# An attention and mixture-of-experts layer: causal masks moved from TensorE to VectorE, the attention loop written out, the division moved to the fold

## The chip, the cores and the metric

One core of one Trainium2 chip. The time is device microseconds of one execution, the median of three runs. Engines are named as in the profile: PE is TensorE, DVE VectorE, ACT ScalarE, POOL GpSimd, SP SyncE (it only issues DMAs here).

## The reference

The input x has 4096 tokens of 512 features. Two branches on its normalised form are added to it:

```python
xn = layernorm(x)
out = x + attention(xn) + (xn + experts(r) + shared(r))   # r = w_norm * rmsnorm(xn)

# attention: 16 heads of 32, causal, ALiBi
s = q @ k.T / sqrt(32) + slope[h] * (key - query)
s[key > query] = -inf
attention = (softmax(s) @ v) @ wo + bo

# experts: softmax router over 32, the 4 best, at most 256 tokens an expert,
#          (silu(r @ w_gate) * (r @ w_up)) @ w_down, summed by router weight
# shared:  the same form with 1408 columns, times sigmoid(r @ w_shared_gate)
```

Everything is float32.

## The kernel before

Six phases run one after the other, each a block with one instruction stream per engine and semaphores between them: projection (q, k, v, router logits), routing, the shared expert, attention, the 32 experts, and the output (out-projection, gather of expert rows, sum). To keep float32 accuracy on the fast matmul form, q and k are split in a high and a low part; a score matmul contracts 3 x 32 rows of these and two rows of ALiBi bias.

Attention works unit by unit. A unit u is one head's block of 512 queries (j = u % 8 is the block); it has 2j + 2 pairs of key tiles of 128. An order written out by `attention_plan` is walked by every engine, each doing its part of a step:

- `max`: TensorE computes scores with queries on partitions, up to 512 keys wide, into one of three PSUM slots `at_ps_a` (line 905). VectorE reduces them to a maximum (line 796). When a unit's pieces are done VectorE makes the negative maxima `at_neg_max` (line 802).
- `turn`: TensorE transposes these into a row (line 915), VectorE splits it in two parts (lines 809, 811), SyncE writes it by DMA as two more rows of q (line 852).
- `score`: TensorE computes the scores again, now with keys on partitions and the maximum taken off by the two extra rows (line 924), in one of three slots `at_ps_b`. ScalarE takes the exponential (line 729). GpSimd adds the two tiles of a pair (line 765, `at_both`), except where j = 0.
- `burst`: TensorE multiplies up to four pairs by v (line 946) and sums them by a matmul with ones (line 952), four key tiles beside each other in four column groups.
- `out` and `comb`: ScalarE copies both sums out of PSUM (lines 736, 738); TensorE folds the four groups of the values (line 964), VectorE copies the result (line 817), and SyncE stores it (line 865). The four groups of exponential sums are stored as they are (line 858).

Causal masks: a diagonal tile gets a second matmul of a bfloat16 identity with a table of -1e30, accumulated on the scores: line 909 for maxima, line 928 for scores.

The plan covers two heads, 16 units, and is the body of a loop: 7 passes by `Fori`, and once more written out without the parts for a next pass. Each head's q, k and v are loaded whole by eight DMAs. Maxima of the first four units run ahead of the loop, and 20 pairs ahead in it.

Afterwards the expert phase loads all exponential sums, adds and inverts them on VectorE (lines 1605, 1607) and stores them; the output phase spreads each inverse over 32 rows by a matmul (line 1847) and multiplies (line 1792) before the split in two parts (lines 1748, 1782) and the out-projection (line 1863).

Of the kernel before, what the change touches and what calls it, by code (L numbers as in the profile page):

```python
# [15 lines left out]
P = 128  # L16
# [507 lines left out]
AHEAD = 2  # L524
WRAP = 4
TURN_LEAD = 3
TURN_LAG = 3
GROUP = 4
BEHIND = 2
P_SLOTS = 8  # L530
A_SLOTS = 3

# [6 lines left out]
def numbered(steps, base):  # L539

    out, n = [], 0
    for step in steps:
        if step[0] in ("max", "turn", "comb"):
            step = (step[0], step[1], (base + n, n % A_SLOTS, n == 0), *step[2:])
            n += 1
        out.append(step)
    return out, n


def attention_plan():  # L550

    n_u, stream, turn = 2 * NB, [], None
    for u in range(n_u):
        j = u % NB
        since = 0
# [8 lines left out]
        turn = ("turn", u)  # L564
        if u in (WRAP - 1, n_u - 1):
            stream.append(turn)
            turn = None
    ahead = 1 + stream.index(("turn", WRAP - 1))
    before = [("load", 0, 0)] + stream[:ahead]
    queue = stream[ahead:]  # L570
    queue += [(s[0], s[1] + n_u, *s[2:]) for s in stream[:ahead]]
    n_max = sum(s[0] == "max" for s in stream)
    starts, n = [], 0
    for u in range(n_u):
        starts.append(n)
        n += 2 * (u % NB) + 2
    N_P = n

    plan = [("load", 1, 0)]
    done = 0  # L580

    def maxima(pair, half):
        nonlocal done
        while queue:
            u = queue[0][1]
            due = u < n_u and starts[u] - TURN_LEAD <= pair
            if done > n_max * (pair + 0.5 * half) / (N_P - AHEAD) and not due:
# [7 lines left out]
    windows, outs, combs = [], [], []  # L595
    burst_of = {}

    def burst():
# [7 lines left out]
        if p0 + n == 2 * (u % NB) + 2:  # L606
            outs.append(("out", u, n_v))
        n_v += 1

    def out():  # L610
        while outs:
# [3 lines left out]
            if step[1] == NB - 1:  # L615
                plan.append(("load", 0, 1))

    for u in range(n_u):
        pairs = 2 * (u % NB) + 2
        for p in range(pairs):  # L620
# [6 lines left out]
            if windows and windows[-1][0] == u and windows[-1][3] < GROUP and windows[-1][2] + windows[-1][3] == p:  # L627
# [4 lines left out]
            if len(windows) > 1 and windows[-1][3] == min(BEHIND, GROUP):  # L632
                burst()
    while windows:
        maxima(pair, 0)
        burst()
        pair += GROUP
    maxima(2 * pair, 0)
    out()
    plan.append(("comb", combs.pop(0)))  # L640
    assert not combs and pair >= N_P
    last = [s for s in plan if s[1] < n_u and s != ("load", 0, 1)]
    before, n_before = numbered(before, 0)
    plan, N_A = numbered(plan, n_before)
    last, _ = numbered(last, n_before)
    return before, plan, last, N_A, b, N_P, n_v, burst_of


def attention_phase(nc, t, kept):
# [3 lines left out]
    before, plan, last_plan, N_A, N_B, N_P, N_V, burst_of = attention_plan()  # L653
    N_U = 2 * NB
    R_MAX = 3 * HD + 2
    R_ALL = R_MAX + 2
    with ctx:
# [6 lines left out]
        neg_max = sb("at_neg_max", [P, TB])  # L664
        max_row = sb("at_max_row", [TB, 2, 2, P], F32R)
        o_sb = sb("at_o", [P, 2, BLK])
        s_sb = sb("at_s", [P, 2, BLK])
        z_sb = sb("at_z", [P, 2, P])
        mask_q = sb("at_mask_q", [P, P], BF16)
        mask_k = sb("at_mask_k", [P, TB * P], BF16)  # L670
        ident_b = sb("at_ident_b", [P, P], BF16)
        mask_f = sb("at_mask_f", [P, (1 + TB) * P])
# [11 lines left out]
        loaded = [sem(f"at_loaded{i}") for i in range(2)]  # L684
        v_loaded = [sem(f"at_v_loaded{i}") for i in range(2)]
        head_done = [sem(f"at_head_done{i}") for i in range(2)]
# [7 lines left out]
        both_done = sem("at_both_done")  # L694
        v_done = sem("at_v_done")
# [1277 lines left out]
```

## Time and profile before

| | us |
|---|---|
| median of 3 runs | 4468.61 (4468.34 to 4482.43) |
| profiled execution, its own time | 4471.12 |
| its span | 4469.3 |
| projection and routing | 0 to 487 |
| shared expert | 487 to 1217 |
| attention | 1217 to 3677 |
| experts | 3677 to 4243 |
| output | 4243 to 4469 |

Over the whole span TensorE is busy 3933.3 us (88%), VectorE 2528.0 (57%), GpSimd 2172.4 (49%), ScalarE 1673.4 (37%). A matmul's end is modelled and overlaps the next one's start, so TensorE's share is read from start to start, in the order of time, rather than from the sum of durations. A row in order of time has the start, the time of the piece, engine, line, operation, out<-in, the count that was merged into it and, in brackets, the idle time ahead of it and what ended that.

### The profile page before, as it was taken

The page shows a single profiled execution, that of the slowest core. Times are in us where ns is not written, and L with a number is a line of the kernel's source. Part 1 is how long each engine was busy: PE and PEld are TensorE (multiplying, and loading weights), DVE is VectorE, ACT ScalarE, POOL GpSimd, SP SyncE. Part 2 cuts the span into 40 slices and gives each one's busy share as a digit, 9 for nine tenths or more (in the row PEclk, how much of TensorE's full clock was granted, in tenths as well). Part 3 has the DMA queues.
Part 4 walks back from the last instruction along what each step waited for, and adds up shares of the span by engine and source line. Part 5 has one row for each costly group of instructions (what it writes and reads, how often), then busy time and mean ns, then how long its engine had stood idle before and what let it go on. Part 6 is the DMA issues. An engine that isn't in the chain of part 4 may idle for free. (4 is left out here: it accounts for less than half of the span.)

```text
span 4469.3 us, 75350 instructions
## 1 busy us (share of the span) xinstructions
PE 3933.3 (88%) x22091; PEld 2459.9 (55%) x22116; DVE 2528.0 (57%) x4395; ACT 1673.4 (37%) x3115; POOL 2172.4 (49%) x1979
## 2 busy tenths in 40 slices
PE   5995599999888998898899988988989987888787
PEld 4774488888744444444444444444444437877644
DVE  6766422222275655565566555655656636777666
ACT  1112000000035555555555555555555543433310
POOL 4434455000035655565555555655555655555465
PEclk9998799999979999999999999999999998999988
DMA  5575211111021011101110110111011006665487
GB/s 183 215 259 207 64 38 67 48 38 38 28 64 39 5 40 39 38 6 39 40 36 8 40 39 8 36 39 39 5 39 39 6 6 210 201 199 190 146 287 235
DMA packets 197182, 369.22 MB, mean 83 GB/s; under 512 B 40448, under 2 KB 107264, under 8 KB 191616
## 3 DMA queue, kind: packets, MB, share of 16 engines
q1 hardware_dynamic: 160224, 284.11, 20.7%
q0 software_dynamic: 19456, 50.42, 3.7%
q10 hardware_dynamic: 17120, 30.09, 2.1%
q8 instruction: 180, 2.95, 0.3%
q14 instruction: 202, 1.65, 0.1%
HBM read 245.16 MB, written 119.37 MB: 82 GB/s over the span
## 5 line engine op out<-in xcount | busy, mean ns | idle before, releaser
L765 POOL TENSOR_TENSOR at_both<-at_ex 128x512 f32<-128x512 f32 x1120 | 1349.9, 1233 | 1095.2 <-ACT at_ex L729 1092.4
L796 DVE TENSOR_REDUCE at_part_max<-at_ps_a 128x1 f32<-128x512 f32 (+3 forms) x2304 | 1338.6, 637 | 574.0 <-PE at_ps_a L905 430.9
L729 ACT ACTIVATE at_ex<-at_ps_b 128x512 f32<-128x512 f32 (+1 forms) x2304 | 1173.0, 597 | 716.5 <-PE at_ps_b L924 498.4
L924 PE MATMUL at_ps_b<-at_q,at_k 100*128 100x512 f32 (+1 forms) x2304 | 985.2, 430 | 101.7 <-ACT at_ex L729 74.1
L905 PE MATMUL at_ps_a<-at_k,at_q 98*128 98x512 f32 (+3 forms) x2304 | 971.2, 425 | 36.9 <-DMA at_k<-scratch_alibi_s 26.4
L924 PEld LDWEIGHTS at_ps_b<-at_q,at_k 100*128 100x128 f32 x2304 | 450.3, 196 | 396.9 <-issue 207.3
L946 PE MATMUL at_ps_o<-at_ex,at_v 128*32 128x512 f32 (+1 forms) x4608 | 576.8, 596 | 60.5 <-POOL at_both L765 56.9
L905 PEld LDWEIGHTS at_ps_a<-at_k,at_q 98*128 98x128 f32 x2304 | 455.5, 198 | 174.0 <-DVE at_part_max L796 99.2
L1305 PE MATMUL sh_ps_h<-sh_fT,kept_shared_in 128*128 128x512 f32 x2112 | 495.0, 391 | 23.8 <-DMA sh_fT<-scratch_fT_part 23.8
L1305 PEld LDWEIGHTS sh_ps_h<-sh_fT,kept_shared_in 128*128 128x128 f32 x2112 | 398.1, 189 | 107.2 <-DMA sh_fT<-scratch_fT_part 24.7
L1257 DVE TENSOR_TENSOR sh_hid<-sh_ps_h,sh_gate 128x512 f32<-128x512 f32 x88 | 60.9, 692 | 538.9 <-ACT sh_gate L1238 538.9
L952 PE MATMUL at_ps_s<-at_both,at_ones 128*32 128x512 f32 x2240 | 341.9, 582 | 0.0
L1238 ACT ACTIVATE sh_gate<-sh_ps_h 128x512 f32<-128x512 f32 x88 | 52.7, 598 | 666.3 <-PE sh_ps_h L1305 666.3
L946 PEld LDWEIGHTS at_ps_o<-at_ex,at_v 128*32 128x32 f32 x4608 | 120.8, 111 | 311.6 <-issue 205.0
L1641 PE MATMUL ex_ps_h<-ex_xT,ex_w_in 128*128 128x256 f32 (+1 forms) x2304 | 282.2, 283 | 6.9 <-POOL ex_w_in L1464 5.6
L1641 PEld LDWEIGHTS ex_ps_h<-ex_xT,ex_w_in 128*128 128x128 f32 (+1 forms) x2304 | 281.2, 182 | 10.6 <-issue 6.0
L1464 POOL TENSOR_TENSOR ex_w_in<-ex_raw_in,ex_w_in 128x1408 fp32r<-128x1408 f32 x64 | 205.4, 3227 | 162.8 <-DVE ex_w_in L1556 162.8
L817 DVE COPY at_z<-at_ps_a 128x128 f32<-128x128 f32 x128 | 37.3, 291 | 384.0 <-PE at_ps_a L964 384.0
L1317 PE MATMUL sh_ps_y<-kept_shared_out,sh_hid_part 128*128 128x512 f32 x1056 | 253.7, 389 | 0.0
L1653 PE MATMUL ex_ps_y<-ex_w_out,ex_hid_part 128*128 128x512 f32 (+1 forms) x576 | 165.1, 436 | 67.3 <-DVE ex_hid_part L1592 67.3
L1317 PEld LDWEIGHTS sh_ps_y<-kept_shared_out,sh_hid_part 128*128 128x128 f32 x1056 | 198.3, 188 | 41.3 <-DVE sh_hid_part L1263 0.3
L749 POOL MEMSET at_q<- 4x4096 f32 x1 | 3.5, 3506 | 435.9 <-POOLq L1178 435.9
(170 smaller groups left out, 3940.8 us busy)
## 6 DMA issues: line engine op xcount, KB each, us to landing
at_q<-scratch_q_part SPq DMA_DIRECT2D x48, 512.0 KB
at_k<-scratch_k_part SPq DMA_DIRECT2D x48, 512.0 KB
ex_raw_in<-in_w_gate SPq DMA_DIRECT2D x32, 704.0 KB, 4.4
ex_raw_in<-in_w_up SPq DMA_DIRECT2D x32, 704.0 KB, 6.3
scratch_fT_part<-pr_fT SPq DMA_DIRECT2D x8, 2048.0 KB, 17.8
scratch_q_part<-pr_qk_part SPq DMA_DIRECT2D x16, 1024.0 KB, 5.3
scratch_k_part<-pr_qk_part SPq DMA_DIRECT2D x16, 1024.0 KB, 8.6
sh_fT<-scratch_fT_part SPq DMA_DIRECT2D x8, 2048.0 KB, 8.7
```

Source lines behind the costliest of these rows:

```text
L729: act.activation(ex[:, pair % P_SLOTS, b % 2, c0:], ps_b[b % 3][:, c0:], ACT.Exp).then_inc(b_free, 1)
L765: pool.tensor_tensor(both[:, s, c0:], ex[:, s, 0, c0:], ex[:, s, 1, c0:], ALU.add).then_inc(both_done, 1)
L796: dve.reduce_max(part_max[:, i % TB, k0 // MAXW:k0 // MAXW + 1], ps_a[slot][:, 0:width], AX.X).then_inc(a_free, 1)
L905: mm = pe.matmul(bank[:, 0:width], q[g][0:R_MAX, i * P:(i + 1) * P], k[g][0:R_MAX, k0:k0 + width], start=True, stop=not diagonal)
L924: mm = pe.matmul(ps_b[b % 3][:, c0:], k[g][0:R_ALL, kt * P:(kt + 1) * P], q[g][0:R_ALL, j * BLK + c0:(j + 1) * BLK], start=True, stop=r < 0)
L946: pe.matmul(ps_o[y * HD:(y + 1) * HD, c0:], v[g][:, kt, :], ex[:, s, kt % 2, c0:], start=kt < TB, stop=kt >= TB * j)
L952: mm = pe.matmul(ps_s[y * HD:(y + 1) * HD, c0:], ones[:, :], both[:, s, c0:], start=p < TB, stop=p >= 2 * j + 2 - TB)
L1305: mm = pe.matmul(ps_h[n % 2][:, g], w_in[:, j, g, c, f * P:(f + 1) * P], fT[:, s, i, c], start=c == 0 and x == 0, stop=c == KC - 1 and x == 2)
L1317: mm = pe.matmul(ps_y[:, k], hid_part[:, n % 2, i, k * P:(k + 1) * P], w_out[:, j, f], start=f == 0 and x == 0, stop=f == FC - 1 and x == 2)
L1464: pool.tensor_tensor(w_in[:, i, 1, g], raw_in[:, i, g], as_f32(w_in[:, i, 0, g]), ALU.subtract).then_inc(in_lo, 1)
L1641: mm = pe.matmul(ps_h[n % 2][0:FP[f], g], w_in[:, i, b, g, c, f * P:f * P + FP[f]], xT[:, a, c], start=c == 0 and m == 0, stop=c == KC - 1 ...
L1653: mm = pe.matmul(ps_y[:, s], hid_part[0:FP[f], a, f, s * P:(s + 1) * P], w_out[0:FP[f], i, b, f], start=f == 0 and m == 0, stop=f == FC - ...
```

## The change

- The loop over passes goes. The plan covers all 128 units and is written out for each engine with constant waits. Maxima keep a lead of 20 pairs to the end of the program.
- Loads come in pieces of 512 columns, eight DMAs each; the first two heads' 16 pieces stand at the start, the others one after every second burst. A load waits for the load before last.
- A turn is placed 5 pieces behind its unit's last (3 before), at the latest 3 pairs ahead of its unit; a burst comes 3 pairs behind its last pair (2 before).
- No mask matmul is left. On the diagonal tiles of the scores VectorE writes -1e30 over the masked part of PSUM by a predicated copy, and ScalarE waits for it. The diagonal pieces of the maxima are masked and reduced by one `tensor_tensor_reduce`.
- The fold takes both sums. VectorE inverts the folded exponential sums and multiplies, in the place of the copy. Storing, adding, inverting and spreading the sums in later phases goes.
- ScalarE's copy at `out` no longer waits for the store of the unit before last; VectorE's multiply does.

```diff
-TURN_LAG = 3
+TURN_LAG = 5
-BEHIND = 2
+BEHIND = 3
+N_U = H * NB
...
+    plan = [("load", h, c) for h in range(2) for c in range(NB)] + stream[:ahead]
...
+        if loads and n_v % 2:
+            plan.append(("load", *loads.pop(0), n_v))
...
-            if len(windows) > 1 and windows[-1][3] == min(BEHIND, GROUP):
+            if windows[0][1] + windows[0][3] + BEHIND == pair:
                 burst()
...
+                        act.wait_ge(b_done, b + 1)
+                        if kt >= TB * (u % NB):
+                            act.wait_ge(causal_done, TB * u + kt - TB * (u % NB) + 1)
...
-                            act.wait_ge(z_stored[u % 2], it * Z_STORE * NB + Z_STORE * (u // 2) + Z_STORE)
                             act.activation(o_sb[:, u % 2], ps_o[:, :], ACT.Copy).then_inc(o_free, 1)
-                            act.wait_ge(s_stored[u % 2], it * 16 * NB + 16 * (u // 2) + 16)
...
+                    if step[0] == "score" and step[3] >= TB * (step[1] % NB):
+                        _, u, b, kt, c0 = step
+                        w = (kt - TB * (u % NB) + 1) * P - c0
+                        causal = mask_f[:, MAXW + TB * P - w:]
+                        dve.wait_ge(b_done, b + 1)
+                        dve.copy_predicated(ps_b[b % 3][:, c0:c0 + w], causal.bitcast(I32), causal).then_inc(causal_done, 1)
...
+                        if k0 + width == P * (i + 1):
+                            dve.tensor_tensor_reduce(masked[:, i % TB, 0:width], ps_a[a % A_SLOTS][:, 0:width],
+                                                     mask_f[:, MAXW - width:MAXW], 1.0, MASKED, ALU.add, ALU.max,
+                                                     accum_out=part).then_inc(a_free, 1)
+                        else:
+                            dve.reduce_max(part, ps_a[a % A_SLOTS][:, 0:width], AX.X).then_inc(a_free, 1)
...
+                        dve.reciprocal(inv[:, u % 2], ps_a[a % A_SLOTS][:, P:2 * P]).then_inc(inv_done, 1)
+                        dve.wait_ge(inv_done, u + 1)
+                        if u >= 2:
+                            dve.wait_ge(z_stored[u % 2], 16 * TB * (u // 2))
+                        dve.tensor_tensor(z_sb[:, u % 2], ps_a[a % A_SLOTS][:, 0:P], inv[:, u % 2],
+                                          ALU.mult).then_inc(a_free, 1)
...
-                            diagonal = k0 + width == P * (i + 1)
-                            if diagonal:
-                                mm = pe.matmul(bank[:, width - P:width], ident_b[:, :], mask_q[:, :],
-                                               start=False, stop=True)
-                            if r >= 0:
-                                w = (r + 1) * P - c0
-                                mm = pe.matmul(ps_b[b % 3][:, c0:c0 + w], ident_b[:, :], mask_k[:, TB * P - w:],
-                                               start=False, stop=True)
+                        for n, src in enumerate((o_sb, s_sb)):
                             for y in range(TB):
+                                mm = pe.matmul(bank[y * HD:(y + 1) * HD, n * P:(n + 1) * P], fold[:, :],
+                                               src[:, u % 2, y * P:(y + 1) * P], start=True, stop=True)
...
-                pe.wait_ge(z_made, b * KC + c + 2 * KC - 1)
-                pe.matmul(ps_i[c % 2][:, :], spread[:, c].rearrange("p g d -> p (g d)"), inv_rows[:, bass.ds(b * BLK, BLK)],
-                          start=True, stop=True).then_inc(i_done, 1)
-                dve.tensor_tensor(z[:, c % 2], att[:, i, c], ps_i[c % 2][:, :], ALU.mult).then_inc(z_made, 1)
+                act.activation(z_part[:, i, 0, c], att[:, i, c], ACT.Copy).then_inc(z_hi, 1)
```

VectorE at a fold inside attention, before. `at_z` is the folded result, `at_part_max` the maxima of the pieces:

```order
L792 REGISTER_ALU
L796 TENSOR_REDUCE at_part_max<-at_ps_a 128x1 [waits at_a_done]
L815 REGISTER_ALU
L816 REGISTER_ALU [waits at_a_done]
L817 COPY at_z<-at_ps_a 128x128 [waits at_z_stored0]
L792 REGISTER_ALU
L796 TENSOR_REDUCE at_part_max<-at_ps_a 128x1 [waits at_a_done]
```

VectorE at a fold that falls among the diagonal tiles, after; `at_ps_b` is a score tile and `at_inv` the inverse of the sums:

```order
L768 COPY_PREDICATED at_ps_b<-at_mask_f 128x128 [waits at_b_done]
L783 TENSOR_REDUCE at_part_max<-at_ps_a 128x1 [waits at_a_done]
L768 COPY_PREDICATED at_ps_b<-at_mask_f 128x256 [waits at_b_done]
L779 ISA at_masked,at_part_max<-at_ps_a,at_mask_f 128x256 [waits at_a_done]
L779 ISA at_part_max 128x1
L805 RECIPROCAL at_inv<-at_ps_a 128x128 [waits at_a_done]
L809 TENSOR_TENSOR at_z<-at_ps_a,at_inv 128x128 [waits at_z_stored1,at_inv_done]
L768 COPY_PREDICATED at_ps_b<-at_mask_f 128x384 [waits at_b_done]
L783 TENSOR_REDUCE at_part_max<-at_ps_a 128x1 [waits at_a_done]
```

One copy became a reciprocal and a multiply, a diagonal maximum two instructions, and a predicated copy stands ahead of the maximum at each diagonal score.

SyncE at the start of attention, before. `at_q`, `at_k`, `at_v` are the operands of a head, `at_max_row` the maxima:

```order
L840 DMA at_q<-scratch_q_part 32x4096 x3
L840 DMA at_k<-scratch_k_part 32x4096 x3
L845 DMA at_k<-scratch_alibi_s 2x4096 [waits at_ones_dve]
L846 DMA at_v<-scratch_v 128x1024
L852 DMA at_q<-at_max_row 1x4x128 [waits at_a_free]
L852 DMA at_q<-at_max_row 1x4x128
```

The same place after, the last of 16 pieces and the first row of maxima:

```order
L826 DMA at_q<-scratch_q_part 32x512 [waits at_loaded1_1]
L826 DMA at_q<-scratch_q_part 32x512 x2
L826 DMA at_k<-scratch_k_part 32x512 x3
L830 DMA at_k<-scratch_alibi_s 2x512
L831 DMA at_v<-scratch_v 128x128
L847 DMA at_q<-at_max_row 1x4x128 [waits at_ones_done,at_a_free]
L847 DMA at_q<-at_max_row 1x4x128
```

Eight DMAs stood ahead of the first row of maxima, and now there are 128.

## Rows read from the trace of the kernel before

**Rows 1.** Head of the page, the execution as a whole

```profile
span 4469.3 us, 75350 instructions
```

**Rows 2.** Busy time by stretch (us): length, then busy and count of each engine, granted clock

```profile
1243.00:3677.00 2434.00, 2231.90 (x13732) 1080.28 (x13756) 1452.31 (x2815) 1306.71 (x2567) 1349.95 (x1120) 0.96 0.13 28
...
1744.00:1760.00 16.00, 15.86 (x83) 7.83 (x83) 9.46 (x18) 8.57 (x19) 8.51 (x8) 0.82 0.03 7
...
1866.00:1886.00 20.00, 12.93 (x66) 5.89 (x70) 5.22 (x10) 7.71 (x14) 2.92 (x3) 0.74 0.25 55
```

**Rows 3.** TensorE in order of time (start us, us), without and with masks

```profile
1703.16 0.40 PE L924 MATMUL at_ps_b<-at_q,at_k 100*128 100x512 f32 x1
...
1703.63 0.40 PE L924 MATMUL at_ps_b<-at_q,at_k 100*128 100x512 f32 x1
...
1710.40 0.39 PE L924 MATMUL at_ps_b<-at_q,at_k 100*128 100x512 f32 x1
...
1710.99 0.28 PE L924 MATMUL at_ps_b<-at_q,at_k 100*128 100x256 f32 x1
```

**Rows 4.** VectorE in order of time, in brackets idle time before and its releaser

```profile
1703.36 4.47 DVE L796 TENSOR_REDUCE at_part_max<-at_ps_a 128x1 f32<-128x512 f32 x8 [2.50 <-PE at_ps_a L905]
...
1798.32 0.29 DVE L817 COPY at_z<-at_ps_a 128x128 f32<-128x128 f32 x1 [1.64 <-PE at_ps_a L964]
```

**Rows 5.** Instruction groups by shape (busy us, mean ns), and two reciprocals by line

```profile
L796 DVE TENSOR_REDUCE at_part_max<-at_ps_a 128x1 f32<-128x512 f32 x1920 | 1218.9, 682 | 498.5 <-PE at_ps_a L905 430.9 <-PE at_ps_a L909 60.5
...
L796 DVE TENSOR_REDUCE at_part_max<-at_ps_a 128x1 f32<-128x128 f32 x128 | 35.3, 276 | 5.8 <-PE at_ps_a L909 5.4
...
L1100 DVE RECIPROCAL ro_one<-ro_one x1: 353/353/353, 418.5 to 418.5; 128x32 f32<-128x32 f32 x1
...
L1607 DVE RECIPROCAL ex_inv<-ex_sums x1: 3352/3352/3352, 4199.4 to 4199.4; 128x512 f32<-128x512 f32 x1
```

**Rows 6.** Expert stage, VectorE line 1590 (min/median/max ns), then VectorE and GpSimd in time

```profile
L1590 DVE CAST ex_hid_part<-ex_hid x96: 289/294/3991, 3709.2 to 4229.1; 128x256 fp32r<-128x256 f32 x64, 96x256 fp32r<-96x256 f32 x32
...
3809.84 3.09 DVE L1590 CAST ex_hid_part<-ex_hid 128x256 fp32r<-128x256 f32 x1
3812.96 3.28 DVE L1592 TENSOR_TENSOR ex_hid_part<-ex_hid,ex_hid_part 128x256 fp32r<-128x256 f32 x1
...
3809.56 6.40 POOL L1464 TENSOR_TENSOR ex_w_in<-ex_raw_in,ex_w_in 128x1408 fp32r<-128x1408 f32 x2 [5.30 <-DVE ex_w_in L1556]
```

**Rows 7.** Waits in attention (us in total, times, longest), then TensorE in order of time

```profile
ACT at_o L736 <- DMA scratch_att_v<-at_z: 89.5, 7, 13.4
...
1573.36 0.79 PE L924 MATMUL at_ps_b<-at_q,at_k 100*128 100x512 f32 x1 [3.51 <-issue]
...
1743.20 0.80 PE L924 MATMUL at_ps_b<-at_q,at_k 100*128 100x512 f32 x1 [10.58 <-ACT at_ex L729]
...
1878.55 0.79 PE L924 MATMUL at_ps_b<-at_q,at_k 100*128 100x512 f32 x1 [3.93 <-issue]
```

**Rows 8.** Start of attention: SyncE issuing loads, TensorE at the first score

```profile
1224.69 1.29 SPq L840 DMA_DIRECT2D at_q<-scratch_q_part  x3
...
1269.42 0.79 PE L924 MATMUL at_ps_b<-at_q,at_k 100*128 100x512 f32 x1
```

**Rows 9.** One output block in the chain that ended last; SyncE ahead of that stage

```profile
4284.34 5.33 PE ou_ps_z L1863 x12
...
4290.53 1.05 PE ou_ps_i L1847 x2
...
4309.13 0.76 DVE ou_acc L1818
...
4310.04 0.70 DVE ou_z_part L1782
...
4310.97 0.79 PE ou_ps_z L1863
...
4238.54 0.32 SPq L1438 DMA_DIRECT2D kept_inv_rows<-scratch_att_inv  x1
```

More of the change, by code:

```diff
@@ L568, in attention_plan @@
     ahead = 1 + stream.index(("turn", WRAP - 1))
-    before = [("load", 0, 0)] + stream[:ahead]
+    plan = [("load", h, c) for h in range(2) for c in range(NB)] + stream[:ahead]
     queue = stream[ahead:]
[L571 to L579, printed above, removed]
+    n_max = sum(s[0] == "max" for s in queue)
+    starts, N_P = [], 0
+    for u in range(N_U):
+        starts.append(N_P)
+        N_P += 2 * (u % NB) + 2
+    final = N_P // 8
+    rate = sum(s[0] == "max" for s in stream) / N_P
     done = 0
@@ L583, in maxima @@
         nonlocal done
+        at = pair + 0.5 * half
+        target = rate * at
+        if at > N_P - final:
+            before = rate * (N_P - final)
+            target = before + (n_max - before) * (at - N_P + final) / (final - 2 * NB - TURN_LEAD)
         while queue:
-            u = queue[0][1]
-            due = u < n_u and starts[u] - TURN_LEAD <= pair
-            if done > n_max * (pair + 0.5 * half) / (N_P - AHEAD) and not due:
+            if done > target and starts[queue[0][1]] - TURN_LEAD > pair:
                 break
@@ L614, in out @@
             combs.append(step[1])
[L615 to L620, printed above, removed]
+            if step[1] % NB == NB - 1 and step[1] // NB + 2 < H:
+                loads.extend((step[1] // NB + 2, c) for c in range(NB))
+    for u in range(N_U):
+        for p in range(2 * (u % NB) + 2):
             for half in range(2):
@@ L631, in attention_plan @@
             pair += 1
-            if len(windows) > 1 and windows[-1][3] == min(BEHIND, GROUP):
+            if windows[0][1] + windows[0][3] + BEHIND == pair:
                 burst()
     while windows:
-        maxima(pair, 0)
         burst()
-        pair += GROUP
-    maxima(2 * pair, 0)
-    out()
+        out()
     plan.append(("comb", combs.pop(0)))
[L641 to L646, printed above, removed]
+    assert not combs and not loads and not queue and pair == N_P
+    numbers, n = {}, 0
+    for step in plan:
+        if step[0] in ("max", "turn", "comb"):
+            numbers[step] = n
+            n += 1
+    return plan, numbers, burst_of
 def attention_phase(nc, t, kept):
     ctx, sb, ps, sem = open_scope(nc)
-    before, plan, last_plan, N_A, N_B, N_P, N_V, burst_of = attention_plan()
-    N_U = 2 * NB
+    plan, numbers, burst_of = attention_plan()
     R_MAX = 3 * HD + 2
     R_ALL = R_MAX + 2
+    LOADS = 16 * 8
     with ctx:
@@ L1867, in work @@
                                       stop=True).then_inc(o_done, 1)
-                            if i == 0 or not last:
-                                inverses(it + i, 1 - i, k)
                 with pe.Fori(0, ITS) as it:
@@ L1909 @@
 FINISH = (
[L1911 removed]
+    ("wo", [P, 2, KC, D], F32R),
 )
```

476 lines of the change are left out of this document (190 added, 286 removed).

## The prediction, made before the kernel was run

> **What bounds the kernel now.** I read the stretches table first [rows 2]: attention, from 1243 to 3677 us, is 2434 of the 4469.3 us span [rows 1], and nearly all of the edit lies there. TensorE shows 2231.9 us busy, VectorE 1452.3, ScalarE 1306.7, GpSimd 1350.0. That does not settle the bound, since a matmul's busy time overlaps its neighbours'. So I went to the order of time. A pair of one score and one maximum matmul, both 512 wide, starts every 0.47 us when nothing waits (1703.16 to 1703.63), and takes 0.59 us when a mask matmul stands between (1710.40 to 1710.99) [rows 3]: one mask costs TensorE 0.12 us. VectorE empties its three PSUM slots during a burst of value matmuls and then starves: 1.64 us before a fold, 2.50 us before a maximum [rows 4]. So TensorE leads by a little, and VectorE cannot use all of the rest.
>
> The waits list and the order of time then show two stalls in each of seven loop passes. One: ScalarE waits up to 13.4 us for the store of an earlier fold, seven times 89.5 us in all, which stops TensorE for 10.58 us in the pass shown [rows 7]. Two: the loop's end drains everything; TensorE is busy 12.93 of the 20 us from 1866 to 1886. After each the granted clock is low for a while: 0.82 in 1744 to 1760 and 0.74 in 1866 to 1886, where 1.0 is the 2.4 GHz level and 0.5 the 1.2 GHz level [rows 2].
>
> I count in units: one unit is one head's block of 512 queries, on average 18 scores, 18 maxima, 2 bursts of four pairs and half a burst of two. There are 128. A pass of 16 units takes 1878.55 - 1573.36 = 305.2 us [rows 7]. First stall: 10.6 + 0.18 x 16 = 13.5 us. Second: 7.1 idle + 0.26 x 20 = 12.3 us. Attention from its first score at 1269.42 [rows 8] to 3677 is 2407.6 us; less 7 x 25.8 = 181 that leaves 2227, or 17.4 us a unit.
>
> **The change part by part.** It removes 1024 mask matmuls: 8 x 0.12 = 1.0 us of TensorE a unit. It adds four fold matmuls a unit, about 0.2 us. TensorE alone would go from 17.4 to about 16.6, or 16.3 if the later bursts also spare the waits on GpSimd's sums.
>
> VectorE gets the work instead. Today it is busy 1452.3 / 128 = 11.35 us a unit. Added per unit:
> - four predicated copies. The nearest rows are reduces of a PSUM tile, 276 ns at 128 wide and 682 at 512 [rows 5], so 411 and 547 between. A head has 14 of 128, 14 of 256, 2 of 384 and 2 of 512: 12.1 us, or 1.5 a unit.
> - a reciprocal of 128 columns. Between 32 columns at 353 ns and 512 at 3352 [rows 5] the slope is 6.25 ns, so 953 ns. The multiply costs what the copy that it replaces did, 290 ns [rows 4]: +0.95.
> - four diagonal maxima become two instructions each. The second writes one column; no row has it. Bounds: nothing, and the 276 ns of a small reduce [rows 5]. I take 0.12 each: +0.5 (0 to 1.1).
>
> The gap at a burst stays as well. I take 1.9 us for a burst of four, between 1.64 and 2.50 and nearer to the first, since the longer gap belongs to stretches where VectorE had been done early; 1.0 for a burst of two: 2 x 1.9 + 0.5 = 4.3. The order gives 157 of the 512 masks among the last three steps ahead of a burst; these fill the gap: -0.45. Sum: 11.35 + 1.5 + 0.95 + 0.5 + 4.3 - 0.45 = 18.15 us a unit. Today the same sum is 11.35 + 4.3 = 15.65, under the measured 17.4. So the bound moves from TensorE to VectorE, which is the core of this forecast.
>
> A wait is added with it. Each exponential of a diagonal tile now waits for VectorE's mask, and the mask stands in VectorE's queue behind up to three maxima; behind the exponential stand ScalarE's next ones, and TensorE waits for their PSUM slots. This has no separate price while VectorE is the bound.
>
> The second price of a mask is GpSimd. The predicated copy reads mask and data from SBUF. In the expert stage a copy from SBUF to SBUF lasted 3.09 us (median 0.294, largest 3.991), and the two-input subtraction behind it 3.28 us, both ending within 0.3 us of the ends of the GpSimd adds that ran from 3809.56 in two pieces of 3.2 us [rows 6]. In attention GpSimd is busy 1350 / 2434 = 55% of the time with adds of 1350 / 1120 = 1.21 us [rows 2]; an instruction that must wait for such an add to end waits 0.55 x 0.60 = 0.33 us on average. Four a unit is 1.3 to 1.4 us, of which some 0.4 falls into burst gaps: +1.0. Bounds: 0, if the copy is not held, and 2.0, if it finds GpSimd always busy. With it a unit is 19.15 us.
>
> The Trainium skill, page "SBUF — State Buffer", section "Who interferes with whom", says that a VectorE instruction with two SBUF inputs contends with a GpSimd instruction that reads SBUF, and that whichever starts first has the shared port until it ends. The trace agrees [rows 6], and by this rule the diagonal maxima, with one input in PSUM, stay free.
>
> Stalls: a fold's result is now waited for by VectorE, no longer by ScalarE, and the loads come in pieces of 512 columns, spread over the bursts, so the first stall has no cause left. The straight program has no loop end, so the second goes too: -181 us. These are the gains.
>
> Against them, the start. SyncE now issues 128 load DMAs (16 pieces of 8) before the first row of maxima. Three of today's take 1.29 us [rows 8], so 0.43 each, and a piece 3.5 us: the last is issued at about 1225 + 6 (the first piece waits for a memset) + 16 x 3.5 = 1287. VectorE's third row copy waits for the first row's DMA, and 11 maxima of u = 3 stand behind it (0.56 each by [rows 4], and the turn behind them: 6.8 us): first score at 1296 instead of 1269.4, +27 us (10 to 35). Later, the last block of a head gets its row only 4 scores and 4 maxima, some 2.5 us, ahead; VectorE's two copies, two row DMAs of SyncE at 0.43 or more each and their landing must fit in, and a piece of loads may be in front: 1.2 us a head is my estimate, +19 us (0 to 50). In the last 20 pairs no maxima are left and VectorE is not the bound: -8 us.
>
> Attention after: 26.4 + 27 + 128 x 19.15 + 19 - 8 = 2515.6 against 2434, so +82 us.
>
> After attention: the output stage loses four inverse matmuls a block, 1.05 us each [rows 9]. A block takes 4310.97 - 4284.34 = 26.6 us; TensorE would fall to 22.4, but VectorE's chain (a block has 16 sums of 0.76 and four low parts of 0.70 [rows 9], 15 us, and the first low part must wait for ScalarE's cast, which stands behind the last block's store) ends near 24: 2.7 us for 7 blocks, 19, and 3.5 for the first. The expert stage's end no longer waits for the inverses' two DMAs (4238.54 to 4243) [rows 9]: 4.5. Together -27 us.
>
> Total: 4469.3 + 82 - 27 = 4524 us. The profiled execution was 4471.1 us, 1.8 over its span and 2.5 over the median, so on the scale of the median: 4523 us.
>
> **The rivals.**
> Not held by GpSimd (the copy's data come another way, or the collisions miss): a unit is 18.15, 128 us less, 4395 us. For it: today's reduces and PSUM reads show no such stretching. Against: both inputs lie in one SBUF tile. This ends on the faster side.
> TensorE stays the bound: VectorE's gaps turn out to be slack that masks and reciprocals fill. A unit is 16.3, so 128 x 2.85 = 365 us less: 4158. For it: VectorE idle 40% of attention [rows 2]; against: the idle time is at bursts, where the three slots are empty.
> Masks in step with GpSimd: each finds a fresh add running, 0.7 us instead of 0.35, another 1.0 a unit: 4651 us. It starts to decide where GpSimd has a backlog through the four diagonal tiles. The rows of the expert stage show just this locking [rows 6]. This and my forecast are slower; they need a unit above 18.7 us, as 54 / 128 = 0.42 below 19.15 the total is even.
>
> **How the numbers follow.** Held by GpSimd, VectorE the bound, 0.50, own range 4450 to 4590; not held 0.28 (4335 to 4455); TensorE the bound 0.08; in step 0.14. What a measurement can tell from no change is 0.3%, 13 us. Faster: 0.08 of the first case, 0.24 of the second, all of the third: 0.40. Same 0.08. Slower 0.52. The range 4330 to 4630 leaves out the third case, little of the second and two thirds of the fourth.
>
> **What the profile after would show.** VectorE's busy time in attention near 1900 to 2000 us; predicated copies with a median near 0.3 us and a mean near 0.7, some over 1.2; maximum matmuls waiting for VectorE above 300 us in total, today little; both stalls gone and the clock at full speed from some 20 us behind the first score; that first score near 1296; output blocks of 24 us. I am wrong if predicated copies have mean equal to median, or if VectorE's gaps before maxima shrink below 1 us.

## The result, and the profile of the changed kernel

The changed kernel takes 4600.61 us (median of 4 runs, 4596.26 to 4604.41), the kernel before 4473.52 in the same comparison (4468.34 to 4482.43). The ratio is 1.028, 95% interval 1.0259 to 1.0305: slower by 2.8%, some 127 us. The forecast was 4523, slower by 54; the time lies in its range, but above the likeliest case's own.

The head of the page: span, busy times, and the granted clock in 40 slices.

```profile
span 4595.9 us, 65590 instructions
...
PE 4039.0 (88%) x22051; PEld 2448.9 (53%) x22052; DVE 2878.5 (63%) x5507; ACT 1682.9 (37%) x3109; POOL 2184.1 (48%) x1979
...
PEclk9997899999879999999999999999999988999988
```

The table by stretches, from the first score to the last fold, before (1269.4 to 3677.1) and after. The columns are the length, the busy time and count of TensorE's matmuls, its weight loads, VectorE, ScalarE and GpSimd, then the granted clock, the DMA share and GB/s.

```profile
1269.00:3677.00 2408.00, 2208.39 (x13673) 1067.05 (x13697) 1428.51 (x2766) 1306.71 (x2567) 1349.95 (x1120) 0.96 0.13 29
...
1296.00:3848.00 2552.00, 2357.01 (x13701) 1067.78 (x13701) 1806.88 (x3903) 1318.64 (x2561) 1363.39 (x1120) 0.93 0.08 25
```

That stretch is 2551.9 us against 2407.7 before: +144.2. The start adds 27.2, and all that follows the last fold gives 44.8 back (747.4 us against 792.2); together 126.6, the difference of the two spans. So the stretch of scores holds the whole loss and the whole error: the forecast had +54.5 there. VectorE is busy 378 us more than before in it (1806.9 against 1428.5), yet stands idle for 745 of 2552 us: it is fuller, but not full. The clock is 0.93 (0.96 before, and that with the two stalls a pass still in it).

The groups of instructions that the change touches (line, engine, operation, out<-in, shapes, count | busy us, mean ns | idle time ahead and what ended it):

```profile
L768 DVE COPY_PREDICATED at_ps_b<-at_mask_f 128x256 f32<-128x256 int32 x224 | 155.4, 694 | 0.3 <-PE at_ps_b L890 0.3
L805 DVE RECIPROCAL at_inv<-at_ps_a 128x128 f32<-128x128 f32 x128 | 122.6, 958 | 272.8 <-PE at_ps_a L926 272.8
...
L768 DVE COPY_PREDICATED at_ps_b<-at_mask_f 128x128 f32<-128x128 int32 x224 | 122.5, 547 | 35.3 <-PE at_ps_b L890 35.3
...
L779 DVE DVE_READ_ACCUMULATOR2_ANT at_part_max<- 128x1 f32 x497 | 39.3, 79 | 0.0
```

The waits of attention (waiting engine and line <- what it waited for: us in total, times, longest):

```profile
ACT at_ex L723 <- PE at_ps_b L890: 693.8, 385, 6.2
...
DVE at_part_max L783 <- PE at_ps_a L874: 353.3, 176, 5.4
PEld at_ps_b L890 <- ACT at_ex L723: 305.5, 639, 1.4
...
ACT at_ex L723 <- DVE at_ps_b L768: 271.6, 297, 2.2
...
PE at_ps_b L890 <- ACT at_ex L723: 115.1, 263, 1.5
```

The waits make a ring. VectorE is late with masks (272 us of ScalarE's time); ScalarE is then late with the slots of the scores, which TensorE feels as 902 short waits of its matmuls and weight loads, the longest 1.5 us (a matmul's and its weight load's can be the same moment); and further on both ScalarE (694 us) and VectorE (353 us) wait for TensorE. So TensorE is held up in many small pieces and later holds the others up. Where it holds them up is seen in order of time. Here are 16 us of the trace: a stretch with six diagonal scores, over the end of one head and the start of the next, and the burst of four pairs behind it.

```profile
1928.16 0.80 DVE L768 COPY_PREDICATED at_ps_b<-at_mask_f 128x128 f32<-128x128 int32 x1 [0.82 <-PE at_ps_b L890]
...
1932.07 0.50 PE L890 MATMUL at_ps_b<-at_q,at_k 100*128 100x512 f32 x1 [0.92 <-ACT at_ex L723]
...
1932.36 0.60 ACT L723 ACTIVATE at_ex<-at_ps_b 128x512 f32<-128x512 f32 x1 [0.34 <-DVE at_ps_b L768]
...
1935.91 3.63 PE L905 MATMUL at_ps_o<-at_ex,at_v 128*32 128x512 f32 x16
...
1938.49 2.76 PE L911 MATMUL at_ps_s<-at_both,at_ones 128*32 128x512 f32 x8
...
1941.33 0.60 ACT L731 ACTIVATE at_o<-at_ps_o 128x512 f32<-128x512 f32 x1 [5.12 <-remote]
...
1942.02 1.29 DVE L783 TENSOR_REDUCE at_part_max<-at_ps_a 128x1 f32<-128x512 f32 x2 [5.31 <-PE at_ps_a L874]
```

And the same stretches in the table, with another burst of four pairs for comparison:

```profile
1925.03:1935.91 10.88, 8.24 (x42) 3.31 (x42) 9.93 (x22) 5.04 (x10) 3.45 (x4) 0.94 0.00 1
1935.91:1941.25 5.34, 5.34 (x26) 1.24 (x25) 0.69 (x1) 0.29 (x1) 1.27 (x1) 0.50 0.01 4
...
2031.10:2033.87 2.77, 2.77 (x26) 0.85 (x25) 1.04 (x2) 0.53 (x2) 2.41 (x2) 1.00 0.00 0
```

In 1925 to 1936 VectorE is busy 9.93 of 10.88 us, the bound, and TensorE waits: it has 42 matmuls, 24 of them of the burst that starts at 1925.03, and is idle for 2.6 us. Its clock falls towards the end of that (0.94 on average). Then comes the burst at a granted clock of 0.50, the 1.2 GHz level. It takes 5.34 us; at 1.00 it takes 2.77. While it runs ScalarE and VectorE have nothing to do for 5.12 and 5.31 us. That is the part which the forecast did not have: a stretch in which VectorE is last is paid for a second time, by the burst behind it.

Take all bursts of four pairs, each from its first value matmul to the end of its last sum. Before, 12 of the 250 recorded have a part at the low level and take 4.27 us on average instead of 2.78: 18 us in all. After, 64 of 253 have one, with 4.64 us: 64 x 1.86 = 119 us. (With the few that these counts leave out, 14 and 66 of 256 have one, and cost 21 and 123 us: the same difference.) The 101 us between them are close to the 90 by which the stretch of scores was missed. The mean clock of 0.93 says that it was low for some 360 of the 2552 us (2 x 0.07 x 2552), and the slow bursts hold two thirds of that; what the rest costs, in scores and maxima, is not priced here.

### The profile page after: what moved, and what is told of

It reads as the page before. It is cut to its first block and busy times, and to the rows that moved or that the text cites. A ratio compares the mean times of both kernels' runs of the same rounds, so it can differ in the third digit from the quotient of the medians.

```text
span 4595.9 us, 65590 instructions
## 1 busy us (share of the span) xinstructions
PE 4039.0 (88%) x22051; PEld 2448.9 (53%) x22052; DVE 2878.5 (63%) x5507; ACT 1682.9 (37%) x3109; POOL 2184.1 (48%) x1979
## 5 line engine op out<-in xcount | busy, mean ns | idle before, releaser
L723 ACT ACTIVATE at_ex<-at_ps_b 128x512 f32<-128x512 f32 (+1 forms) x2304 | 1192.6, 596 | 975.3 <-PE at_ps_b L890 693.8
L783 DVE TENSOR_REDUCE at_part_max<-at_ps_a 128x1 f32<-128x512 f32 x1792 | 1153.0, 681 | 362.0 <-PE at_ps_a L874 353.3
L890 PE MATMUL at_ps_b<-at_q,at_k 100*128 100x512 f32 (+1 forms) x2304 | 997.4, 436 | 145.9 <-ACT at_ex L723 115.1
L890 PEld LDWEIGHTS at_ps_b<-at_q,at_k 100*128 100x128 f32 x2304 | 444.0, 193 | 587.4 <-ACT at_ex L723 305.5
L905 PE MATMUL at_ps_o<-at_ex,at_v 128*32 128x512 f32 (+1 forms) x4608 | 660.2, 673 | 2.9 <-POOL at_both L751 2.9
L874 PEld LDWEIGHTS at_ps_a<-at_k,at_q 98*128 98x128 f32 x2304 | 453.2, 197 | 349.1 <-DVE at_part_max L783 141.2
L911 PE MATMUL at_ps_s<-at_both,at_ones 128*32 128x512 f32 x2240 | 364.5, 618 | 0.0
L768 DVE COPY_PREDICATED at_ps_b<-at_mask_f 128x128 f32<-128x128 int32 (+3 forms) x512 | 317.6, 621 | 36.9 <-PE at_ps_b L890 36.8
L805 DVE RECIPROCAL at_inv<-at_ps_a 128x128 f32<-128x128 f32 x128 | 122.6, 958 | 272.8 <-PE at_ps_a L926 272.8
L779 DVE CUSTOM_DVE_ANT_0 at_masked<-at_ps_a,at_mask_f 128x128 f32<-128x128 f32 (+3 forms) x512 | 242.9, 479 | 53.8 <-PE at_ps_a L874 50.8
```

The costliest lines, as they stand in the source:

```text
L723: act.activation(ex[:, pair % P_SLOTS, b % 2, c0:], ps_b[b % 3][:, c0:], ACT.Exp).then_inc(b_free, 1)
L768: dve.copy_predicated(ps_b[b % 3][:, c0:c0 + w], causal.bitcast(I32), causal).then_inc(causal_done, 1)
L779: dve.tensor_tensor_reduce(masked[:, i % TB, 0:width], ps_a[a % A_SLOTS][:, 0:width], mask_f[:, MAXW - width:MAXW], 1.0, MASKED, ALU.add, ...
L783: dve.reduce_max(part, ps_a[a % A_SLOTS][:, 0:width], AX.X).then_inc(a_free, 1)
L874: pe.matmul(bank[:, 0:width], q[g][0:R_MAX, i * P:(i + 1) * P], k[g][0:R_MAX, k0:k0 + width], start=True, stop=True).then_inc(a_done, 1)
L890: pe.matmul(ps_b[b % 3][:, c0:], k[g][0:R_ALL, kt * P:(kt + 1) * P], q[g][0:R_ALL, j * BLK + c0:(j + 1) * BLK], start=True, stop=True).the ...
```

## The experiments

Each ran in three rounds beside the kernel before, which had medians of 4473.3 to 4477.7 us in them. "Slow bursts" are those just counted, with what they cost above 2.78 us each; the counts miss up to two slow bursts a kernel. In the names, te is a mask put by TensorE again and add is one put as a sum.

| kernel | us | ratio to before (95%) | slow bursts, their cost |
|---|---|---|---|
| changed kernel | 4600.6 | 1.0282 (1.0259 to 1.0305) | 64, 119 us |
| both_te | 4358.6 | 0.974 (0.9723 to 0.9757) | 11, 16 us |
| score_te | 4352.3 | 0.972 (0.9703 to 0.9737) | 15, 24 us |
| max_te | 4609.1 | 1.0299 (1.0282 to 1.0316) | 75, 113 us |
| score_add | 4527.0 | 1.011 (1.0091 to 1.0128) | 61, 96 us |
| twice | 4519.3 | 1.0103 (1.0087 to 1.012) | 21, 30 us |
| mask_first | 4667.0 | 1.0432 (1.0414 to 1.0449) | 76, 106 us |
| recip_copy | 4555.8 | 1.0184 (1.0167 to 1.0201) | 79, 118 us |
| early_score_te | 4327.0 | 0.9668 (0.9651 to 0.9684) | 16, 22 us |
| add_twice | 4461.6 | 0.9974 (0.9962 to 0.9987) | 6, 9 us |
| thrice | 4559.6 | 1.0184 (1.0159 to 1.0208) | 4, 6 us |
| early_lead | 4244.4 | 0.948 (0.9457 to 0.9503) | 0 |
| after_lead | 4531.0 | 1.013 (1.0107 to 1.0153) | 59, 68 us |
| lag_only | 4319.3 | 0.9652 (0.9636 to 0.9668) | 15, 24 us |
| lead_add | 4449.7 | 0.9938 (0.9922 to 0.9955) | 56, 72 us |

**Masks back to TensorE: both, the scores' alone, the maxima's alone.** The edit for the scores; the maxima's is the same with `mask_q`, and puts the plain maximum back on VectorE:

```diff
-                            act.wait_ge(causal_done, TB * u + kt - TB * (u % NB) + 1)
...
-                        dve.copy_predicated(ps_b[b % 3][:, c0:c0 + w], causal.bitcast(I32), causal).then_inc(causal_done, 1)
...
+                        if r >= 0:
+                            w = (r + 1) * P - c0
+                            mm = pe.matmul(ps_b[b % 3][:, c0:c0 + w], ident_b[:, :], mask_k[:, TB * P - w:],
+                                           start=False, stop=True)
```

> The changed kernel (straight program, early fold division, loads in pieces) with all masks put by TensorE again, as before. Theory A (what the forecast missed is TensorE's clock: VectorE's masks make TensorE wait in the diagonal stretches, the granted clock falls to its 1.2 GHz level, and the burst that follows takes 4.8 us instead of 2.78): with the masks gone from VectorE the waits go, under 8% of the four-pair bursts are slow (26% in the changed kernel), a unit takes 17.6 us, 4295 us in all. Rival B (the slow bursts come from the straight program or the reciprocal at each fold, not from the masks): slow bursts stay near 25%, a unit near 18.5 us, 4410 us. Rival C (clock irrelevant, all of the loss is VectorE's busy time): 4250 to 4300 with slow bursts still above 15%.

> The changed kernel with only the scores' masks put by TensorE again; the maxima's masks stay with VectorE. Saves VectorE 4 x 0.62 us a unit and takes away ScalarE's wait for VectorE; costs TensorE 0.5 us a unit. Theory A: the unit falls from 19.95 by more than those 2.5 us less the part hidden in burst gaps (0.4), because the slow bursts go too: 17.3 us a unit, 4260 us. Rival C (only VectorE's busy time counts): 17.9 us, 4330 us, slow bursts as before.

> The changed kernel with only the maxima's masks put by TensorE again. On VectorE the masked maximum with its accumulator read is 0.55 us on average, the plain one 0.48, so 0.3 us a unit is saved; TensorE gets 0.5 us a unit that it has free. Theory A: 4596 less 40 = 4555 us, slow bursts still above 20%. Rival (the maxima's masks are half of the loss): 4450 us.

Measured: 4358.6, 4352.3 and 4609.1 us. Two steps are settled. All of the change but the masks (the straight program, the early division, the pieces of loads) is its good part: both_te is 2.6% below the kernel before, 119 us in this comparison. And the whole of the loss, 248 us, is the scores' masks on VectorE; moving the maxima's masks changes little either way (score_te is 6 us faster than both_te, and max_te, expected at 4555 us, is 8 us slower than the changed kernel; both are the net of VectorE's price and of TensorE's). Rival B of the first expectation falls: slow bursts go from 64 to 11. The unit, 19.94 us in the changed kernel, is 18.07 and 18.05 here, more than the 17.6 and 17.3 expected, so both totals missed theory A's, by 64 and 92 us. In its total score_te lies nearer to rival C's 4330; what decides against C is the number of slow bursts, 15 for 64. The stretch of scores in score_te:

```profile
1296.00:3599.00 2303.00, 2227.84 (x14182) 1059.40 (x14181) 1531.97 (x3386) 1320.13 (x2556) 1354.64 (x1119) 0.98 0.09 28
```

TensorE 97% busy and VectorE two thirds: TensorE is the bound again.

**Masks without a second SBUF input.**

```diff
-                        dve.copy_predicated(ps_b[b % 3][:, c0:c0 + w], causal.bitcast(I32), causal).then_inc(causal_done, 1)
+                        dve.tensor_tensor(ps_b[b % 3][:, c0:c0 + w], ps_b[b % 3][:, c0:c0 + w], causal,
+                                          ALU.add).then_inc(causal_done, 1)
```

> The changed kernel with the scores' masks put by VectorE as a sum of the PSUM scores and the mask in SBUF (one SBUF input) in place of the predicated copy (two SBUF inputs); nothing else moves. If GpSimd's adds hold the predicated copy up (forecast: 0.25 to 0.35 us each), the sum's durations are near their least for each width, 0.38 us on average against 0.62, and the largest under 0.8 instead of 1.54. Theory A: 4 x 0.25 us a unit directly, 128 us, and fewer slow bursts, together 4430 us (4400 to 4480). Rival D (the copies are not held by GpSimd; 0.62 is their own time): durations and total as in the changed kernel, 4590 us.

Measured: 4527.0, a gain of 74 instead of the hoped-for 170, and outside the expected 4400 to 4480. The durations (min/median/max ns) of the 512 masks, first in the changed kernel, then here:

```profile
L768 DVE COPY_PREDICATED at_ps_b<-at_mask_f x512: 277/552/1542, 1297.5 to 3840.6; 128x128 f32<-128x128 int32 x75, 128x256 f32<-128x256 int32 x74, 128x512 f32<-128x512 int32 x11, 128x384 f32<-128x384 int32 x11
```

```profile
L768 DVE TENSOR_TENSOR at_ps_b<-at_ps_b,at_mask_f x512: 276/410/699, 1296.5 to 3771.2; 128x128 f32<-128x128 f32 x75, 128x256 f32<-128x256 f32 x74, 128x512 f32<-128x512 f32 x11, 128x384 f32<-128x384 f32 x11
```

The least is the same, 277 and 276; the stretched durations are gone. Only the copies of 128 and 256 columns are stretched, 547 ns on average against 289 for the sum and 694 against 420; those of 384 and 512 columns last as long as the sums. The 512 copies are busy 317.6 us, 0.62 each, the sums 198.5, 0.39 each: 0.23 us of hold-up a mask, 0.93 a unit, 119 us of VectorE's time. Taking it away gives only 74, 23 of them from cheaper slow bursts: rival D falls, and the hold-up is real but partly hidden. ScalarE's wait for masks is halved with it (146.0 us for 271.6) and the slow bursts stay (61 for 64), so the size of that wait does not set their number. The Trainium skill, page "SBUF — State Buffer", section "Who interferes with whom", says that a VectorE instruction with at most one SBUF input, outside the 2-port perf modes, does not contend with GpSimd; the trace agrees, 699 ns being the longest sum.

**More work for TensorE.** The diagonal scores and maxima are multiplied twice, later three times, into the same slot:

```diff
-                        pe.matmul(ps_b[b % 3][:, c0:], k[g][0:R_ALL, kt * P:(kt + 1) * P],
-                                  q[g][0:R_ALL, j * BLK + c0:(j + 1) * BLK], start=True, stop=True).then_inc(b_done, 1)
+                        again = 2 if kt >= TB * j else 1
+                        for _ in range(again):
+                            mm = pe.matmul(ps_b[b % 3][:, c0:], k[g][0:R_ALL, kt * P:(kt + 1) * P],
+                                           q[g][0:R_ALL, j * BLK + c0:(j + 1) * BLK], start=True, stop=True)
+                        mm.then_inc(b_done, 1)
```

> The changed kernel, every diagonal score and every diagonal maximum multiplied twice by TensorE into the same PSUM slot (same result; 8 matmuls a unit more, 0.235 us each by their pace, 1.9 us a unit, 240 us of TensorE's time in all), so that TensorE is busier in the stretches in which it waits for VectorE. Theory A (waiting TensorE lets the granted clock fall and the next burst runs at half speed): slow bursts fall from 26% to under 10%, which gives back up to 0.85 us a unit, and the later masks cost some of it: 4480 to 4600 us, not slower than the changed kernel. Rival E (the clock falls for another reason, its level has nothing to do with TensorE's waits): the slow bursts stay and the added work shows as 0.5 to 1.9 us a unit, 4660 to 4840 us.

> The changed kernel with every diagonal score and diagonal maximum multiplied three times. The slow bursts are nearly gone with two already (8%), so a third brings back at most 0.2 us a unit and costs up to 1.9 us of TensorE and a later mask: 4560 to 4700 us, above the kernel with two (4519). If it comes out below 4519, TensorE's idle time in these stretches was still what set the clock.

Measured: 4519.3 and 4559.6. With 1024 matmuls more than the changed kernel, this one is 81 us faster. This is the experiment that tells the clock as a cause from the clock as a symptom: nothing but TensorE's own activity was raised, VectorE and ScalarE have the same work, ScalarE's wait for the masks stays (277.5 us for 271.6), and the slow bursts fall from 64 to 21, their cost from 119 to 30 us. Rival E falls. The third multiplication brings the remaining 24 us and costs 40 + 24 = 64: two is the best of the three. The stretch of scores with two:

```profile
1296.00:3768.00 2472.00, 2328.69 (x14713) 1203.71 (x14716) 1791.98 (x3903) 1322.92 (x2561) 1364.83 (x1120) 0.98 0.09 26
```

Beside the changed kernel's row: VectorE 1792 us busy (1807 there), clock 0.98 for 0.93, 80 us less.

**Masks ahead in VectorE's queue.** In VectorE's program each mask is put ahead of up to two maxima that stood in front of it.

```diff
...
+                        while at > len(order) - 2 and order[at - 1][0] == "max":
+                            at -= 1
+                    order.insert(at, step)
```

> The changed kernel with each score's mask moved ahead of up to two maxima in VectorE's order; the same instructions on every engine. Theory F (much of the loss is where the mask stands in VectorE's queue: ScalarE waits for it 272 us, TensorE for ScalarE's slots, with VectorE's total busy time unchanged): ScalarE's wait falls under 100 us, slow bursts under 15%, total 4480 to 4540 us. Rival C (VectorE is simply full in these stretches): the wait moves to the maxima, slow bursts stay at 26%, 4590 to 4610 us.

Measured: 4667.0, 66 us slower. ScalarE's wait for masks falls only from 272 to 238 us, and TensorE's weight loads now wait for the slots of the maxima:

```profile
PEld at_ps_a L883 <- DVE at_part_max L792: 341.9, 695, 1.8
...
ACT at_ex L723 <- DVE at_ps_b L777: 237.7, 252, 3.8
```

The first was 141.2 us in the changed kernel. Theory F falls. Rival C had it that the wait moves to the maxima, and VectorE is full in these stretches; that the time would grow by 66 us neither had. The slow bursts cost less here (106 us for 119), so the 66 us lie in the waits: the order in the queue moved them to where TensorE feels them more.

**The reciprocal.** (The division is left out.)

```diff
-                        dve.reciprocal(inv[:, u % 2], ps_a[a % A_SLOTS][:, P:2 * P]).then_inc(inv_done, 1)
+                        dve.tensor_copy(inv[:, u % 2], ps_a[a % A_SLOTS][:, P:2 * P]).then_inc(inv_done, 1)
```

> The changed kernel with the reciprocal of each fold replaced by a plain copy, so the division is left out and the attention's values are not divided. VectorE saves 0.96 - 0.29 = 0.67 us a unit. If VectorE sets the pace everywhere, 86 us less: 4515 us. If the reciprocal stands in the refill behind a burst, where VectorE would wait anyway, it is partly free: 4560 us or more.

Measured: 4555.8, just under the second figure. Of 86 us of VectorE's time 45 were on the path. The slow bursts' cost stayed (118 us): the reciprocal stands behind a burst, where VectorE starves, and is no cause of the clock.

**Both cures together.** score_add and twice in one kernel.

> Both cures together in the changed kernel: the scores' masks as a sum with one SBUF input (alone: 4527 us), and the diagonal scores and maxima multiplied twice by TensorE (alone: 4519 us). If the hold-up by GpSimd and the fall of the clock are two separate prices, the gains of 74 and 81 us add up: 4445 us, slow bursts under 8%. If the sum's gain was itself mostly fewer slow bursts, or TensorE becomes the bound by the added 1.9 us a unit, they do not: 4500 us.

Measured: 4461.6, between the two figures expected and nearer to the first: 139 of the 155 us add up. The two prices are mostly separate. What is left above score_te, 109 us, or 124 when the slow bursts of both are taken off (9 and 24 us), is 0.97 us a unit. I put it down to VectorE's own time for the masks and to the matmuls added; no run parts the two.

**The first rows.** In the kernel score_te, the pieces of loads that the first maxima don't need are moved behind the first rows:

```diff
-    plan = [("load", h, c) for h in range(2) for c in range(NB)] + stream[:ahead]
+    plan = [("load", 0, c) for c in range(WRAP)] + stream[:ahead] + [("load", 0, c) for c in range(WRAP, NB)]
...
-    windows, outs, combs, loads = [], [], [], []
+    windows, outs, combs, loads = [], [], [], [(1, c) for c in range(NB)]
```

> The kernel with the scores' masks on TensorE (maxima's masks on VectorE), with the loads reordered: only the four pieces that the first maxima need stand ahead of the first row, the rest of head 0 behind it, and head 1's pieces at every second burst like those of the later heads. The first score moves from 1295 to 1268 or below (forecast: 27 us of the start are the 128 load issues ahead of the first rows): 4352 less 27 to 40 = 4315 to 4325 us. If the later pieces then come late for the maxima, part of it is lost: 4340 us.

Measured: first score at 1264.44 instead of 1294.97, and 4327.0 us, 25 less than score_te and 2 above the expected range. That confirms what made the start late, and about its price (27 us in the forecast).

**The rows of the later blocks.** In early_score_te, and then in others, the maxima go four further ahead and the row of maxima is turned earlier:

```diff
-TURN_LAG = 5
+TURN_LAG = 2
...
-            if done > target and starts[queue[0][1]] - TURN_LEAD > pair:
+            if done > target + 4 and starts[queue[0][1]] - TURN_LEAD > pair:
```

> The kernel with the scores' masks on TensorE and the early first rows (4327 us), with the maxima four further ahead of the scores and the row of maxima turned after 2 maxima of the next block instead of 5. In that kernel TensorE stood 41 us in all ahead of the first score of the heads' last blocks, whose row was only 4 scores ahead; now it is 9. If this wait costs its own time, 25 to 35 us go: 4295 to 4302 us. If the time was hidden by something else that is late as well (the burst that follows needs ScalarE), under 10 us go.

Measured: 4244.4, 83 us less, and 5.2% below the kernel before: the best of all. It has no slow burst at all:

```profile
1263.00:3494.00 2231.00, 2167.26 (x14216) 1041.48 (x14216) 1535.56 (x3391) 1317.62 (x2560) 1356.44 (x1120) 1.00 0.11 31
```

The gain is 50 us above what was expected. The wait for the rows explains some 36 (from the start of the matmul ahead to the start of block 7's first score: 41.0 us over 16 heads, now 5.4), the clock 22. The rest, some 25, has no cause that I could show. Three more kernels were to tell whether in the changed kernel too the late row, not the masks, made TensorE idle; after_lead and lead_add have the edit just shown, lag_only its first half.

> The changed kernel (all masks on VectorE) with the maxima four further ahead and the rows turned after 2 maxima instead of 5; nothing else. Theory A (in the changed kernel the clock falls because TensorE waits for VectorE's masks, the late row is a small part, 25 us of waits): slow four-pair bursts stay above 15%, 4530 to 4575 us. Rival G (the clock falls mostly because of the late row and the crowding of the diagonal maxima that this plan relieves): slow bursts under 8%, 4450 to 4500 us.

> The kernel of 4327 us (scores' masks on TensorE, early first rows) with only the turn moved up from 5 maxima to 2, the maxima no further ahead. The row is then 5 to 6 steps ahead of the heads' last blocks instead of 4. If the row's wait (41 us) is all that the 83 us gain of both changes came from, a half of it comes back: 4290 to 4305 us. If the gain lies in the maxima's lead (VectorE never the last), 4315 to 4327 us.

> The best plan so far (early first rows, maxima four further ahead, turn after 2; 4244 us with the scores' masks on TensorE), but with the scores' masks on VectorE as a sum with one SBUF input. Says what the move of the scores' masks to VectorE costs in this plan and without GpSimd's hold-up. Theory A: VectorE's 1.5 us a unit and the waits behind it stay: 4380 to 4440 us, slow bursts above 10%. Rival G: with the row early enough VectorE has room for them: 4240 to 4300 us.

Measured: 4531.0, 4319.3 and 4449.7. lag_only brings 8 of the 83 us, inside what was expected if the gain lies in the lead of the maxima (the row's wait is 31.1 us for 41.0). The lead without the earlier turn was not run, so the 83 us belong to the two together. after_lead gains 70 us over the changed kernel, at the edge of what theory A allowed, and keeps 59 slow bursts; they are milder (3.93 us for 4.64), which is 51 of the 70 us. Rival G falls. The plan has a part in how far the clock falls, but the masks decide whether it falls: lead_add against early_lead, same plan, is 205 us for the scores' masks on VectorE, and 56 slow bursts against none. lead_add's expected figure (4380 to 4440) was missed by 10 us, rival G's by 150. Of the 205, 72 us are slow bursts. The other 133, 1.04 us a unit and close to add_twice's 0.97 in the other plan, I take for VectorE's time and the waits behind it; no run shows it apart.

## Why the prediction was right or wrong, point by point

- **VectorE becomes the bound** (19.15 us a unit): the direction is right, the size is not. Measured, 19.94: the kernel lost 127 us where 54 were forecast. The failed step is "the gap at a burst stays as well", sized at 1.9 us for a burst of four from [rows 4]. At full clock it is 1.75 us, well met; but a quarter of the bursts run in part or whole at the low level, with a gap of 4.33. The sum has no term for that. The forecast even lists "the clock at full speed from some 20 us behind the first score" as a sign, because it took the low clocks of [rows 2] as belonging to the two stalls alone. Cost: 119 - 18 = 101 us in the bursts. The evidence was to be had: of the 12 slow bursts of the kernel before, each cost 1.5 us, and the change makes TensorE wait elsewhere.
- **VectorE's busy time** was put too high and hid part of the error. Expected 1900 to 2000 us in attention; measured 1826 from 1243 us on, and 1807 from the first score, a rise of 378 us or 2.96 a unit where the terms sum to 4.3. The copies: mean 0.62 instead of 0.71, median 0.55 instead of near 0.3 (half of them are 256 wide and more, and many are held up). The second instruction of a masked maximum: 79 ns instead of 120. And neighbouring instructions overlap: one of 0.91 us starts at 1925.85 and the next at 1926.67, before its end. A unit without the slow bursts' 0.93 us is 19.01, which looks like the forecast's 19.15 by chance: it is lower busy time and more waiting.
- **Held by GpSimd**: right as a mechanism, 0.23 us a mask measured against 0.35, and free with one SBUF input (score_add), as the forecast had it for the diagonal maxima. "Not held" is out. "In step with GpSimd", 4651 us, lay closer to the measured time than the forecast, but by another cause: the hold-up is a third of the 0.7 us that it needs. "TensorE stays the bound" is what the program does once the scores' masks are gone.
- **The reciprocal**: 958 ns against 953 from the slope of [rows 5]; on the path about half of it.
- **Maxima's masks**: 0.5 us a unit were charged. max_te gives them back to TensorE and gains nothing (8 us slower), so in this kernel the charge did not show, though the run gives only the net of both engines' prices.
- **ScalarE's new wait** was given "no separate price while VectorE is the bound". This is where it went wrong in thought. The wait is passed on to TensorE in pieces of up to 1.5 us (the weight loads' wait for ScalarE is 305.5 us in 639 pieces against 155.1 in 286 before, the scores' own 115.1 in 263 against 74.1 in 27), and the clock puts the price on it.
- **Stalls**: both gone as said; both_te shows what that is worth, 119 us with the slower start still in it.
- **Start**: first score at 1296.61, forecast 1296, and early_score_te confirms the cause.
- **Rows of the heads' last blocks**: from the start of the matmul ahead to that of block 7's first score it is 28.7 us over 16 heads, where blocks that don't wait have 3.7: 25 us, forecast 19.
- **After attention**: -44.8 us, forecast -27. A block is 22.05 us, not 24: taking four inverse matmuls off the old block gave 22.4, and VectorE's chain added nothing to that, though TensorE still waits for VectorE's first low part (37.4 us in 7 blocks, 5.3 each; 4.6 to 5.0 before). And the first output matmul starts behind the experts' last one by 16.3 us instead of 26.5, 10 where 4.5 stood.

In sum: start +0, scores +90 (clock +101, row +6, the rest -17), output -18: 72 us above the forecast by the two spans.

## What to carry to other kernels

When work moves from TensorE to an engine that then is last in some stretch, look at the granted clock of what TensorE does next, not only at the new bound: price the following matmuls at both levels. Before giving a mask or a copy to VectorE, count how many of its inputs lie in SBUF while GpSimd runs. And take a change apart before judging it: here one part loses 248 us and the rest wins 119, and moving the maxima and the turn ahead wins 83 more.

## What the runs showed of the hardware that was not expected

- The clock fell without any long idle time: ahead of the slow burst at 1935.91 none of TensorE's matmuls waited for 1 us (the longest wait 0.92), and 42 ran in 10.88 us. The Trainium skill, page "TensorE: Matmul & The Clock Gate", section "A second HAM failure mode: psum-queue depth-cycling", tells of a kernel whose short idle times between groups of matmuls made the clock go back and forth; this trace agrees. Here it costs 119 us of 2552.
- Multiplying 1024 tiles a second time, for nothing, makes the kernel 81 us faster (4519.3 against 4600.6), a third time 40 slower again.
- With GpSimd at work beside it a predicated copy of 128 columns lasts 277 to 1266 ns and one of 256 columns 411 to 1542; a sum with one SBUF input takes at most 300 and 433, and never more than 699 at any width.
